# Three moves in the order of a transformer block's loop: inverse denominators, one layer norm, value copies

## The chip, the cores and the metric

The kernel runs on the 8 cores of one Trainium2 chip. Each core computes two of the 16 batches by itself; nothing passes between cores. The metric is the device time of one execution in microseconds, which is that of the slowest core. TensorE (PE) multiplies, VectorE (DVE), ScalarE (ACT) and GpSimd (POOL) do the rest, SyncE (SP) issues transfers.

## The reference

The input `x` is 16 batches of 512 tokens of 128 numbers, in float32. Three residual steps follow each other:

```
x = x + 0.5 * ffn(layernorm(x))     # 8 experts, the best 2 of each token
x = x + attn(layernorm(x))          # 16 heads of 64, causal, rotary on half of each head
x = x + 0.5 * ffn(layernorm(x))
```

The attention is the larger part: queries, keys and values of all heads by one weight, rotary turning of queries and keys, scores, softmax along the keys, the weighted sum of the values, and an output projection. The feed-forward part picks two of eight experts per token by a softmax over eight logits and multiplies the token by the picked experts' two weight matrices.

## The kernel before, in words

**Tiling.** A batch's 512 tokens are four tiles of 128. The 16 heads are worked off as 8 pairs, and one pair of one batch is a *period*: `p` runs from 0 to 7, and `b` (batch 0, then batch 1) outside it. Each engine has its own program, a `body` with this double loop, written out by hand in an order; semaphores tie the engines together. In period `p` TensorE makes the scores of pair `p` in three units (`UNITS`: the query tile 3; then tiles 2 and 0; then tile 1), for two heads `a` each. VectorE adds the causal mask and takes the maxima (`maxima`, L1130), ScalarE exponentiates and sums (`exps`, L779), TensorE turns the probabilities (`turn_probs`, L542), ScalarE copies them from the accumulator banks to SBUF (`copy_pt`, L791), and TensorE multiplies them by the values (`weigh_values`, L562), which for the last unit happens in the next period.

**Denominators.** `invert` (L1140, L1143) waits for the last exponentials of a pair, takes the reciprocal of their sums and spreads it over 128 columns. TensorE turns the result in the next period (`spread_den`, L575), ScalarE copies it (`copy_r`), VectorE multiplies the attention's output by it (`normalise`, L1155).

**Work for later periods, in slots.** In period `p` the queries and keys of pair `p + 2` are projected (`project`), turned by VectorE (`rotate`, L1089 and L1090: a product with the cosines and a shuffle) and finished by GpSimd (`sum_rotated`, L1298 and L1304). The table `EXTRAS` puts other units in slots `mid`, `post`, `end` and `late` of a period: `V` value products (ScalarE copies them, L769), `L` routing logits (ScalarE copies them, L724, VectorE ranks them, L973 and on), `Y` expert products (VectorE weighs them into `Z`, L1046; behind every second one GpSimd adds the experts up in four instructions, L1318 to L1328), `T` transposes of a normalised tile (L415), `O` output projections (VectorE adds them to the residual, L1187). `T1`, `L1`, `Y1` belong to the first feed-forward part, `T` to the attention, `T2`, `L2`, `Y2` to the last. A unit with shift 1 works ahead for the next batch and exists in batch 0 only, one with shift -1 works behind for the batch before and exists in batch 1 only. All these units share two accumulator banks, in turn: a unit waits until the reader of the unit two places before it in the order is done.

**Norms and gates** run on VectorE at places given by `VECTOR`: `S` statistics, `A` their use (`norm_apply`, L951 for the attention's norm, L945 for the others), `G` ranks, `P` gates (L1008 to L1030). GpSimd takes the inverse root in between (`norm_rstd`, L1289). The attention norm of batch 1 sits in period 5 of batch 0: `S` at place `b`, `A` at place `n`, and its transposes at `late`. Period 0 of batch 0 (`not started`) has an order of its own: there two further rotations follow `invert`.

The functions that the change touches and their callers:

Of the kernel before, what the change touches and what calls it, by code (L numbers as in the profile page):

```python
# [23 lines left out]
QT = S // P  # L24
NPAIR = H // 2
# [72 lines left out]
}  # L98


LOWER_WEIGHTS = {0: (2, 3), 1: (4,), 2: (5,)}


# [11 lines left out]
def extras(p, slot, first, last):  # L115
    own_values = FIRST_VALUES.get(slot, []) if first and p == 0 else []
    return own_values + [u for u in jobs(EXTRAS, p, slot, first, last)
                         if not (first and u[0] == "V" and u[1] == 0 and u[2] < QT)]
# [72 lines left out]
def build(nc, x, w_qkv, w_o, w_r, w_i, w_out, cos_q, sin_q, cos_k, sin_k, ident_d, rank_d, mask_d, out):  # L191
    outer = ExitStack()
    with outer:
# [23 lines left out]
        with ExitStack() as st:  # L217
# [8 lines left out]
            norms = Counts([u for u in order if u[0] in ("T", "T1", "T2")])  # L226
# [153 lines left out]
            with nc.Block() as block:  # L380
# [326 lines left out]
                def _(act):  # L707
# [63 lines left out]
                    def exps(b, p, u):  # L771

                        pair = pair_no(b, 0, p)
                        for a in range(2):

                            act.wait_ge(max_done, unit_no(pair, u, a) + 1)
                            for i in UNITS[u]:
                                cols = slice(PROB_AT[i], PROB_AT[i] + (i + 1) * P)
                                ex = act.activation(probs[:, a, cols], probs[:, a, cols], ACT.Exp, scale=-1.0,  # L779
                                                    bias=negmax[:, a, i:i + 1], accum_out=den[:, p % 2, i, a:a + 1])  # L780
                            ex.then_inc(exp_done, 1)

                    def copy_pt(b, sh, p, u, heads=(0, 1)):

                        pair = pair_no(b, sh, p)
                        for a in heads:

                            act.wait_ge(pt_ready, unit_no(pair, u, a) + 1)
                            for i in UNITS[u]:
                                of = unit_bank(pair, u, a)[:, SCORE_AT[i]:SCORE_AT[i] + (i + 1) * P]  # L790
                                cp = act.activation(probsT[:, a, 0:i + 1, i * P:(i + 1) * P],  # L791
                                                    of.rearrange("p (j c) -> p j c", c=P), ACT.Copy)
                            cp.then_inc(pt_copied, 1)
# [13 lines left out]
                    def run(units, b, first=False):  # L807
                        for kind, sh, i in units:
                            if kind[0] == "T":
                                high(kind[1:], b, sh)  # L810
                            elif kind[0] == "L":
                                copy_logits(kind[1:], b, sh)
                            elif kind == "V":
                                values(b, sh, i, first and sh == 0)
# [28 lines left out]
                    def body(b, first, last):  # L843
                        for p in range(NPAIR):
                            sh, pp = before(p)
                            nsh, pn = after(p, 1)
                            started = not (first and p == 0)

                            if started:
                                copy_pt(b, sh, pp, 2)  # L850
                            route_exps(b, p, "mid", first, last)
                            exps(b, p, 0)
                            run(extras(p, "mid", first, last), b, first)
                            if started:
                                exps(b, p, 1)
                                copy_pt(b, 0, p, 0)
                            else:
                                copy_pt(b, 0, p, 0)
                                exps(b, p, 1)
                            if started:  # L860
                                copy_r(b, sh, pp, first and p == 1)
                            run(extras(p, "post", first, last), b, first)
                            copy_pt(b, 0, p, 1, (0,))
                            exps(b, p, 2)
                            run(extras(p, "end", first, last), b, first)
                            copy_pt(b, 0, p, 1, (1,))
                            run(extras(p, "late", first, last), b, first)

# [19 lines left out]
                def _(dve):  # L888
# [195 lines left out]
                    def rotate(b, sh, p, n):  # L1084

                        r = pair_no(b, sh, p) % 3
                        o = bank_of("K" if n else "Q", b, sh, p)
                        swap = [(i + ROPE // 2) % ROPE for i in range(ROPE)]
                        dve.tensor_tensor(rot[:, r, n, :], o, tables[:, n, :], ALU.mult)  # L1089
                        dve.stream_shuffle(rot[:, r, n + 1, :], o, mask=swap).then_inc(shared_read_dve, 1)  # L1090
# [146 lines left out]
                    def body(b, first, last):  # L1237
                        for p in range(NPAIR):
                            sh, pp = before(p)
                            nsh, pn = after(p, 2)  # L1240
                            started, more = not (first and p == 0), not (last and nsh)

                            maxima(b, p, 0)
                            own(b, p, "a", first, last)
                            if not started:
                                rotate(0, 0, 1, 0)
                            elif more:
                                rotate(b, nsh, pn, 0)
                            run(extras(p, "mid", first, last), b)
                            maxima(b, p, 1)  # L1250
                            if started and more:
                                rotate(b, nsh, pn, 2)
                            own(b, p, "b", first, last)
                            own(b, p, "c", first, last)
                            own(b, p, "d", first, last)
                            maxima(b, p, 2)
                            run(extras(p, "post", first, last), b)
                            own(b, p, "n", first, last)
                            if started:
                                normalise(b, sh, pp, first)  # L1260
                            run(extras(p, "end", first, last), b)
                            own(b, p, "e", first, last)
                            invert(b, 0, p)
                            if not started:
                                rotate(b, nsh, pn, 0)
                                rotate(b, nsh, pn, 2)
                            own(b, p, "f", first, last)
                            run(extras(p, "late", first, last), b)

                    def epilogue():  # L1270
                        finish_attention(B - 1, NPAIR - 1)
# [10 lines left out]
                def _(pool):  # L1282
# [104 lines left out]
                    def body(b, first, last):  # L1387
                        for p in range(NPAIR):
                            started = not (first and p == 0)
                            nsh, pn = after(p, 2)  # L1390
                            more = not (last and nsh)
                            roots(b, p, "a", first, last)
                            if not started:
                                sum_rotated(0, 0, 1, 0)
                            elif more:
                                sum_rotated(b, nsh, pn, 0)
                            run(extras(p, "mid", first, last), b)
                            if started and more:
                                sum_rotated(b, nsh, pn, 2, lambda: roots(b, p, "b", first, last))
                            for n in LOWER_WEIGHTS.get(p, ()) if first else ():  # L1400
                                lower_weights(n)
                            if not (started and more):
                                roots(b, p, "b", first, last)
                            roots(b, p, "cd", first, last)
                            for slot in ("post", "end"):
                                run(extras(p, slot, first, last), b)
                            if not started:
                                sum_rotated(b, nsh, pn, 0)
                                sum_rotated(b, nsh, pn, 2)
                            run(extras(p, "late", first, last), b, last and p == NPAIR - 1)  # L1410
                            roots(b, p, "ef", first, last)
# [95 lines left out]
```

## Time and profile before

| | |
|---|---|
| three runs, median (lowest to highest) | 253.09 us (251.73 to 253.14) |
| the profiled execution, own time | 253.02 us |
| its span on the slowest core, core 0 | 251.2 us |
| spans of the other seven cores | 249.2 to 249.8 us |
| busy on core 0: TensorE, VectorE, ScalarE, GpSimd | 238.4 us (95%), 182.8 (73%), 158.6 (63%), 118.8 (47%) |
| granted TensorE clock | 1.00 (0.999 on two cores) |
| chain that ended last: TensorE, VectorE, ScalarE, GpSimd | 79%, 7%, 7%, 3% |

Times in the rows are microseconds from the span's start, on core 0 unless a group names another. The first period starts at about 34 us, period 5 of batch 0 at 101, batch 1 at 136, the closing part at 228. The median of the runs and the time of the profiled execution agree within 0.1 us.

### The profile page before, as it was taken

Reading aid. Unit: us, or ns where it says so; the run is one execution under the profiler, and the core shown is the slowest. Engines: PE = TensorE matmul, PEld = TensorE weight load, DVE = VectorE, ACT = ScalarE, POOL = GpSimd, SP = SyncE. Lnnn points to the kernel's source line nnn. Section 1 sums busy time; section 2 is a strip of 40 time slices with the busy share of each in tenths; the row PEclk is TensorE's granted clock in tenths of the full one; section 3 lists DMA queues with packets and bytes.
Section 4 is the critical chain, followed back from the end, with each engine's and each line's share of the span. In section 5 each row is a group of like instructions: output and inputs, shape, how many; then the busy total and the mean of one; then the engine's idle time right before and its main releaser. Section 6 shows DMA issues by size and latency. Waiting matters only on the chain.

```text
span 251.2 us, 4507 instructions; the slowest of 8 cores (249.2 to 251.2 us)
## 1 busy us (share of the span) xinstructions
PE 238.4 (95%) x1449; PEld 160.2 (64%) x1449; DVE 182.8 (73%) x621; ACT 158.6 (63%) x488; POOL 118.8 (47%) x114
## 2 busy tenths in 40 slices
PE   7999987799989999989999999899999999999995
PEld 6878755466555758555756575565667655765865
DVE  2675688786998894989575649796674996744694
ACT  2257238377757465576678766878668488584473
POOL 2113449594549757864361705443816070314434
PEclk9999999999999999999999999999999999999999
DMA  5991000000000000000000000000000000000011
GB/s 104 305 323 51 0 0 1 0 3 0 4 0 1 0 3 1 4 0 0 0 3 0 0 4 0 1 3 0 0 4 0 0 3 0 1 3 1 0 31 55
DMA packets 4343, 5.70 MB, mean 23 GB/s; under 512 B 608, under 2 KB 2912, under 8 KB 4192
## 3 DMA queue, kind: packets, MB, share of 16 engines
q1 hardware_dynamic: 3616, 5.18, 7.0%
q10 hardware_dynamic: 704, 0.24, 0.4%
q8 instruction: 12, 0.20, 0.3%
q14 instruction: 11, 0.09, 0.1%
HBM read 4.89 MB, written 0.52 MB: 22 GB/s over the span
## 4 chain that ended last, share of the span: by engine, by line
PE 79%; DVE 7%; ACT 7%; POOL 3%; issue 2%; DVEq 0%; POOLq 0%
PE banks L528 16%; PE banks L542 14%; PE banks L562 13%; PE banks L595 6%; PE banks L402 4%; PE banks L504 4%; PE banks L394 4%; PE banks L395 3%; PE banks L397 3%; ACT probs L779 3%; PE banks L508 3%; PE banks L505 3%; PE banks L575 2%; ACT probsT L791 2%; PE banks L415 2%
## 5 line engine op out<-in xcount | busy, mean ns | idle before, releaser
L779 ACT ACTIVATE probs<-probs,negmax 128x512 f32<-128x512 f32 (+3 forms) x128 | 70.5, 556 | 24.3 <-DVE negmax L1130 24.3
L1130 DVE CUSTOM_DVE_ANT_0 probs<-banks,causal 128x512 f32<-128x512 f32 (+3 forms) x128 | 56.0, 485 | 31.0 <-PE banks L528 30.8
L791 ACT ACTIVATE probsT<-banks 128x512 f32<-128x512 f32 (+3 forms) x128 | 48.6, 435 | 31.3 <-PE banks L542 31.0
L1298 POOL TENSOR_TENSOR rot<-rot,tables 128x512 f32<-128x512 f32 x30 | 38.8, 1292 | 59.4 <-DVE rot L1090 58.2
L542 PEld LDWEIGHTS banks<-ident,probs 128*128 128x128 f32 x320 | 34.9, 141 | 29.5 <-ACT probs L779 14.1
L528 PE MATMUL banks<-rot 64*128 64x512 f32 (+3 forms) x256 | 47.2, 468 | 1.7 <-ACT probsT L791 1.7
L542 PE MATMUL banks<-ident,probs 128*128 128x128 f32 x320 | 46.5, 280 | 0.0
L1304 POOL TENSOR_TENSOR rot<-rot 128x512 f32<-128x512 f32 x30 | 38.5, 1282 | 2.4
L562 PE MATMUL banks<-probsT,V 128*64 128x128 f32 (+3 forms) x256 | 38.2, 439 | 0.4 <-ACT probsT L791 0.4
L528 PEld LDWEIGHTS banks<-rot 64*128 64x128 f32 x256 | 20.8, 185 | 18.4 <-ACT probsT L791 8.7
L562 PEld LDWEIGHTS banks<-probsT,V 128*64 128x64 f32 x256 | 15.9, 136 | 13.7 <-issue 10.1
L779 ACT ACTIVATION_READ_ACCUMULATOR probs<-probs,negmax 128x1 f32 x128 | 24.6, 192 | 0.0
L1318 POOL TENSOR_TENSOR Z<-Z 128x512 f32<-128x512 f32 x8 | 10.2, 1274 | 25.8 <-DVE Z L1046 25.6
L1090 DVE STREAM_SHUFFLE rot<-banks 128x512 f32<-128x512 f32 x30 | 22.1, 737 | 0.0
L1089 DVE TENSOR_TENSOR rot<-banks,tables 128x512 f32<-128x512 f32 x30 | 20.6, 687 | 0.5 <-PE banks L508 0.5
L402 PE MATMUL banks<-zeros 128*128 128x512 f32 x57 | 17.9, 455 | 1.3 <-POOL zeros L1368 1.3
L504 PE MATMUL banks<-xT_hi,W_hi 128*128 128x512 f32 x32 | 15.2, 475 | 0.9 <-issue 0.9
L595 PEld LDWEIGHTS banks<-WoT,OT 128*128 128x128 f32 x128 | 15.1, 192 | 1.0 <-issue 0.8
L595 PE MATMUL banks<-WoT,OT 128*128 128x128 f32 x128 | 15.7, 276 | 0.0
L402 PEld LDWEIGHTS banks<-zeros 128*128 128x128 f32 x57 | 11.9, 220 | 3.8 <-POOL zeros L1368 1.3
L394 PE MATMUL banks<-M_hi,xT_hi 128*128 128x512 f32 x32 | 13.9, 434 | 0.0
L397 PE MATMUL banks<-M_hi,xT_lo 128*128 128x512 f32 x32 | 12.8, 398 | 0.3 <-DVE xT_lo L965 0.3
(102 smaller groups left out, 339.2 us busy)
## 6 DMA issues: line engine op xcount, KB each, us to landing
wn<-in_L_attn_W_qkv_dram SPq DMA_DIRECT2D x1, 1024.0 KB, 10.3
probsT<-in_L_ffn_Wi_dram SPq DMA_DIRECT2D x2, 256.0 KB, 5.8
probsT<-in_L_ffn_Wo_dram SPq DMA_DIRECT2D x2, 256.0 KB, 7.5
wn<-in_L_attn_W_qkv_dram SPq DMA_DIRECT2D x1, 512.0 KB, 12.2
WoT<-in_L_attn_W_o_dram SPq DMA_DIRECT2D x1, 512.0 KB, 12.3
tables<-in_cos_q_dram SPq DMA_DIRECT2D x1, 256.0 KB, 9.7
tables<-in_sin_q_dram SPq DMA_DIRECT2D x1, 256.0 KB, 10.2
tables<-in_cos_k_dram SPq DMA_DIRECT2D x1, 256.0 KB, 10.3
```

Source lines behind the costliest of these rows:

```text
L394: pe.matmul(o, l_hi, r_hi, start=True, stop=False)
L402: pe.matmul(o, zeros[:, 0:P], zeros[:, :], start=True, stop=True)
L504: pe.matmul(o, W_hi[:, w, cols], xT_hi[""][:, :], start=True, stop=False)
L528: mm = pe.matmul(unit_bank(pair, u, a)[:, at:at + n], rot[OWN[a], r, 0, q], rot[OWN[a], r, 2, 0:n], start=(i == UNITS[u][0]), stop=(i == U ...
L542: mm = pe.transpose(unit_bank(pair, u, a)[:, to:to + P], probs[:, a, at:at + P], ident[:, :])
L562: mm = pe.matmul(banks[a * DK:(a + 1) * DK, O_BANK, j * P:S], V[:, j, hd * DK:(hd + 1) * DK], probsT[:, a, j, j * P:S], start=(j == QT - 1 ...
L595: mm = pe.matmul(o[:, i * P:(i + 1) * P], OT[:, p, i * P:(i + 1) * P], WoT[:, p, :], start=(p == pairs[0] and (i == 0 or last and i == QT ...
L779: ex = act.activation(probs[:, a, cols], probs[:, a, cols], ACT.Exp, scale=-1.0, bias=negmax[:, a, i:i + 1], accum_out=den[:, p % 2, i, a: ...
L791: cp = act.activation(probsT[:, a, 0:i + 1, i * P:(i + 1) * P], of.rearrange("p (j c) -> p j c", c=P), ACT.Copy)
L1130: mx = dve.tensor_tensor_reduce(probs[:, a, cols], unit_bank(pair, u, a)[:, at:at + (i + 1) * P], causal[:, S - (i + 1) * P:S], -1.0, 3e38 ...
L1298: pool.tensor_tensor(rot[:, r, n + 1, :], rot[:, r, n + 1, :], tables[:, n + 1, :], ALU.mult).then_inc(sin_done, 1)
L1304: pool.tensor_tensor(rot[:, r, n, :], rot[:, r, n, :], rot[:, r, n + 1, :], ALU.add).then_inc(qk_sum, 1)
```

## The change

Four moves, all of them in the order of one engine's program:

- **VectorE, inverse denominators.** `invert` runs behind the `late` units of its period instead of ahead of them. Two periods keep the old place: the first of all (`not started`) and the last of all (`closing`).
- **VectorE, attention norm.** In period 5 of batch 0 (`NORM_PAIR`) the statistics run ahead of the key rotation. Place `n` moves ahead of the last unit's maxima; only period 5 of batch 0 has work at it.
- **GpSimd.** In that period it takes the root first, then waits until all four tiles are normalised, and only then finishes the rotated keys.
- **ScalarE.** The `end` units (value products 4 and 6 in periods 0 and 1 of both batches, the logits `L1` in period 1 of batch 0 and `L2` in period 4 of batch 1) are copied ahead of the last unit's exponentials.

```diff
+NORM_PAIR = 5
...
             copy_pt(b, 0, p, 1, (0,))
+            run(extras(p, "end", first, last), b, first)
             exps(b, p, 2)
-            run(extras(p, "end", first, last), b, first)
             copy_pt(b, 0, p, 1, (1,))
...
+            opens_norm = p == NORM_PAIR and not last
             maxima(b, p, 0)
...
             maxima(b, p, 1)
             if started and more:
+                if opens_norm:
+                    own(b, p, "b", first, last)
                 rotate(b, nsh, pn, 2)
-            own(b, p, "b", first, last)
+            if not opens_norm:
+                own(b, p, "b", first, last)
             own(b, p, "c", first, last)
             own(b, p, "d", first, last)
+            own(b, p, "n", first, last)
             maxima(b, p, 2)
             run(extras(p, "post", first, last), b)
-            own(b, p, "n", first, last)
             if started:
                 normalise(b, sh, pp, first)
             run(extras(p, "end", first, last), b)
             own(b, p, "e", first, last)
-            invert(b, 0, p)
+            closing = last and p == NPAIR - 1
+            if closing or not started:
+                invert(b, 0, p)
             if not started:
                 rotate(b, nsh, pn, 0)
                 rotate(b, nsh, pn, 2)
             own(b, p, "f", first, last)
             run(extras(p, "late", first, last), b)
+            if not (closing or not started):
+                invert(b, 0, p)
...
             run(extras(p, "mid", first, last), b)
-            if started and more:
+            if p == NORM_PAIR and not last:
+                roots(b, p, "b", first, last)
+                pool.wait_ge(xn_done, norms("T", b, 1) * QT)
+                sum_rotated(b, nsh, pn, 2)
+            elif started and more:
                 sum_rotated(b, nsh, pn, 2, lambda: roots(b, p, "b", first, last))
```

## Rows read from the trace of the kernel before

**Rows 1.** Timeline, periods 2 and 3 of batch 0: start, duration, instruction, [idle before].

```profile
73.45 0.20 DVE L1140 RECIPROCAL inv_den<-den 128x8 f32<-128x8 f32 x1 [0.21 <-ACT probs L779]
74.03 1.28 DVE L1046 TENSOR_TENSOR Z<-banks,gate 128x512 f32<-128x512 f32 x2
...
74.82 0.47 PE L504 MATMUL banks<-xT_hi,W_hi 128*128 128x512 f32 x1 [0.91 <-issue]
...
80.65 1.08 ACT L791 ACTIVATE probsT<-banks 128x512 f32<-128x512 f32 x2
...
81.41 0.70 PE L528 MATMUL banks<-rot 64*128 64x256 f32 x4
```

**Rows 2.** Timeline, the norm before the loop, periods 5 and 6.

```profile
24.85 1.11 DVE L951 TENSOR_SCALAR xn<-X,meanvar,rstd 128x128 f32<-128x128 f32 x4 [1.14 <-POOL rstd L1289]
...
105.71 0.69 DVE L1089 TENSOR_TENSOR rot<-banks,tables 128x512 f32<-128x512 f32 x1
...
106.96 0.30 DVE L926 BATCH_NORM_STATS2 stats<-X 128x6 f32<-128x128 f32 x1
...
108.70 1.02 POOL L1289 TENSOR_TENSOR rstd<-var_eps,minus_half 128x4 f32<-128x4 f32 x1
...
110.15 1.78 DVE L951 TENSOR_SCALAR xn<-X,meanvar,rstd 128x128 f32<-128x128 f32 x4
...
111.30 1.00 PE L415 MATMUL banks<-ident,xn 128*128 128x128 f32 x4 [0.86 <-DVE xn L951]
...
111.57 0.65 ACT L791 ACTIVATE probsT<-banks 128x384 f32<-128x384 f32 x2
...
113.65 0.68 DVE L1130 CUSTOM_DVE_ANT_0 probs<-banks,causal 128x512 f32<-128x512 f32 x1
...
120.32 0.70 PE L528 MATMUL banks<-rot 64*128 64x256 f32 x4
```

**Rows 3.** Timeline, batch 1, end of period 1 and period 2.

```profile
161.22 0.66 PE L415 MATMUL banks<-ident,xn 128*128 128x128 f32 x4 [0.38 <-ACT V L769]
...
169.22 1.05 ACT L791 ACTIVATE probsT<-banks 128x512 f32<-128x512 f32 x2
```

**Rows 4.** Batch 1: timeline of VectorE, period 4; TensorE's waits, 206 to 218 us.

```profile
194.67 0.18 DVE L973 TENSOR_REDUCE top<-logit 128x4 f32<-128x32 f32 x1 [0.96 <-ACT logit L724]
...
PE banks L528 <- ACT probsT L791: 0.5, 2, 0.3
```

**Rows 5.** Timeline, end of period 0 of batch 0.

```profile
43.03 0.53 ACT L779 ACTIVATE probs<-probs,negmax 128x256 f32<-128x256 f32 x1
...
43.79 0.39 PE L397 MATMUL banks<-W_hi,xT_lo 128*128 128x512 f32 x1
44.17 0.20 DVE L1140 RECIPROCAL inv_den<-den 128x8 f32<-128x8 f32 x1 [0.79 <-ACT probs L779]
44.22 0.60 ACT L769 ACTIVATE V<-banks 128x512 f32<-128x512 f32 x1
44.41 0.43 DVE L1143 COPY inv_wide<-inv_den 128x512 f32<-128x512 f32 x1
45.36 0.69 DVE L1089 TENSOR_TENSOR rot<-banks,tables 128x512 f32<-128x512 f32 x1 [0.53 <-PE banks L508]
46.76 0.66 PE L415 MATMUL banks<-ident,xn 128*128 128x128 f32 x4 [0.74 <-DVE rot L1090]
```

**Rows 6.** Timeline, end of period 3 of batch 0: GpSimd's adds and the inverse.

```profile
85.08 1.27 POOL L1318 TENSOR_TENSOR Z<-Z 128x512 f32<-128x512 f32 x1 [1.11 <-DVE Z L1046]
85.39 1.24 DVE L1143 COPY inv_wide<-inv_den 128x512 f32<-128x512 f32 x1
...
87.84 0.45 POOL L1328 TENSOR_TENSOR X<-X,Z 128x128 f32<-128x128 f32 x1
```

**Rows 7.** Timelines of VectorE, period 2: core 0, then core 1.

```profile
69.27 1.31 DVE L1025 TENSOR_TENSOR chosen<-expo,taken 128x32 f32<-128x32 f32 x1
...
68.64 0.19 DVE L1025 TENSOR_TENSOR chosen<-expo,taken 128x32 f32<-128x32 f32 x1
```

## The prediction

> **What bounds the kernel now.** I read the page's busy line and slices first: TensorE is busy 95% of the span at full clock, VectorE 73%, ScalarE 63%. The loop is bound by TensorE, so a change of order on the other engines is worth only what TensorE waits. I therefore read its waits next. In the loop there are few: one in batch 0 before period 3 [rows 1], one before the transposes of the attention norm in period 5 [rows 2], one before a transpose in batch 1's period 1 [rows 3], two for ScalarE's copies in batch 1 [rows 4], and two in period 0 before banks that VectorE still reads, of which one is shown [rows 5]. The timeline of each stretch, engine beside engine, then says what would be late next.
>
> A period works as a chain that repeats: maxima (VectorE), exponentials (ScalarE), transposes, ScalarE's copy, and only then are banks free for the scores of the last tiles. In period 3 the maxima start at 75.3 (the end of the Z pair), the copy 5.35 later at 80.65, and TensorE's scores at 81.41, 0.76 behind the copy's start [rows 1]. TensorE's arrival was nearly as late as the copy. So time saved ahead of this chain is kept only if the maxima start earlier too. That is the test for each gain below.
>
> **Value copy ahead of the exponentials, batch 0, period 0: a cost.** The copy needs TensorE's product, whose last matmul runs to 44.18, and starts at 44.22; the exponentials now run before that, from 43.03 to 44.14 [rows 5]. Behind the copy (0.60) they run from about 44.8 to 45.9. The first period keeps its inverse ahead of the rotations: VectorE's reciprocal waits for these exponentials (44.17 now, 45.9 then), with the copy behind it it takes 0.20 + 0.43, and the rotation that starts at 45.36 can start at 46.5. TensorE's transpose waits for just that rotation, at 46.76 [rows 5]. Everything behind it, value product, second rotation and the next period, moves by the same amount: **+1.1**. Nothing covers it: VectorE's 0.53 of idle before the rotation is already taken off. Bounds 0.9 to 1.2, by how the copy and the reciprocal overlap.
>
> **The same move elsewhere.** In batch 1's period 1 the copy lets TensorE's turn start 0.38 sooner [rows 3]. But the cast of the turned tile then queues behind the exponentials and the second value copy, and the inverse now stands between VectorE's low part and the next maxima, so the maxima come about 0.2 later than now. ScalarE's copy at 169.22 follows its exponentials without idle time [rows 3], so the 0.38 is given back: **0** (bounds -0.4 and +0.2). Routing logits (period 1 of batch 0, period 4 of batch 1) also move ahead. VectorE's ranking waits for that copy, 0.96 idle before 194.67 [rows 4], and starts about 0.7 sooner; the following maxima are ScalarE- and VectorE-bound, and two waits of 0.5 together stand at the end of that chain [rows 4]. They hold in part the plain delay from a transpose to its copy, so I take half: **-0.3** (bounds 0 and -0.5). In batch 0 some 0.4 of it reaches period 2, used next. The other value copies only delay exponentials that have room.
>
> **Inverse behind the late units, batch 0.** At the end of period 2 VectorE waits 0.21 for exponentials, inverts (73.45), and only at 74.03 reads the expert banks that TensorE waits 0.91 for [rows 1] (the row names only "issue"; by the order of the units the query projection needs the bank of the first Z product). With the pair first, it starts at 73.24, or 72.8 with the 0.4 above, and the 0.91 is gone. But the end of that pair is what starts GpSimd's adds. In period 3 the inverse's copy began under such an add (85.08 for 1.27) and took 1.24, where it takes 0.43 at 44.41 [rows 6, 5]: it came out just behind that add, not behind the last of the chain of adds, at 88.29 [rows 6]. In the new order the copy is issued some 0.1 behind the start of GpSimd's first add, so it takes 1.2 too. The maxima then start at 72.8 + 1.2 + 0.24 + 1.2 = 75.45 against 75.3 now, and the scores of the last tiles at 81.6 against 81.41: **+0.2**. Bounds: -0.9 if the copy is not held, +0.6 without the 0.4. Period 3 ends with the same pattern against the last add (87.84 for 0.45 [rows 6]): its maxima start 0.3 late, which delays one rotation and the bank that TensorE wants next: **+0.1** (bounds 0 and 0.4). In the other periods the inverse falls behind the residual addition and delays maxima by 0.2, which ScalarE's idle time hides; that cover gone, each would cost those 0.2.
>
> The Trainium skill says of the SBUF ports (SBUF — State Buffer, "Who interferes with whom") that VectorE's copies and GpSimd exclude each other, and that the one that starts second waits for the whole instruction of the first. By that rule the move of the inverse trades one wait for another, as the row at 85.39 has it; without it this part would be worth -0.9.
>
> **The attention norm, batch 0, period 5.** Now: rotation at 105.71, statistics at 106.96, root on GpSimd from 108.70 (1.02), and the normalising at 110.15, which takes 1.78 beside a GpSimd addition and 1.11 where GpSimd waits, at 24.85 [rows 2]. New: statistics at 105.7, root over 2.76 later (1.74 + 1.02 as now) at 108.5, with the rotation (1.25) in between; normalising from 108.7 to 109.8. TensorE wants it at 110.44 and waits 0.86, and the transposes take 1.00 instead of 0.66 (46.76) [rows 2, 5]: up to 1.2 gained. GpSimd's wait holds back one rotary addition by some 1.3 and nothing else until its rotations of the next period; its reader is period 7. The maxima that now follow the normalising start 0.4 late and still precede ScalarE's exponentials.
>
> Then what is late next: the cast of the turned tile. ScalarE is busy with copies until 112.22 (111.57 + 0.65) [rows 2] however early the tile is, so the cast ends at 112.8. VectorE's low part (about 0.6) and the inverse (0.6) put the next maxima at 114.0, against 113.65 now [rows 2]. By the chain of period 3 the scores of the last tiles then come at 114.0 + 5.35 + 0.76 = 120.1 against 120.32 now [rows 2]. Of 1.2 only 0.2 survives by this sum; a little more, as period 6 has no expert adds: **-0.4** (bounds -0.2 and -1.2), nearer to the chain's end.
>
> **Sum.** +1.1 + 0 - 0.3 + 0.2 + 0.1 - 0.4 = +0.7 on the profiled execution's 253.02, which is 0.07 below the median of the three runs: **253.7**. No DMA is moved, and SP's queue is untouched.
>
> **Spread of the runs.** The profiled core lost a draw in period 2: its second small gate product waited 1.31 behind GpSimd, that of core 1, the same line, 0.19 [rows 7]. The other seven cores show no wait of 0.91 and end 1.4 to 2 earlier, and one of the three runs is 1.36 faster. The change leaves this draw as it is.
>
> **Rivals.** (a) *The gains are kept*: the copy of the inverse is not held, or the chains have more room than I read. Then -0.9 (period 3), -1.2 (norm), -0.4, -0.5 and +1.1 give -1.9: 251.1. For it: every wait removed is on TensorE. Against it: 80.65 and 169.22 start without idle time. Chance 0.13. (b) *No core loses the draw* in most runs: 253.7 - 1.36 = 252.3. For it: the spread of the runs; against it: three of four executions lie high, and nothing ahead of the draw changes its phase. Chance 0.15. (c) *Slower*: the inverse's copy at the end of period 2 waits for GpSimd's whole chain of adds, 85.08 to 88.29 or 3.2 long [rows 6], instead of the first. That puts period 3's maxima 1.9 later with no slack left, 255.6. It decides if that copy lasts over 1.5; the row at 85.39, out after one add, speaks against it. Chance 0.09. (d) *The early copy in period 0 costs nothing*, as it would if the first inverse were not ahead of the rotations: 252.6. The diff keeps it ahead, so 0.03.
>
> My forecast, no change that can be told, has 0.6; its own range is 252.9 to 254.5. The range from 251.4 to 255.0 leaves out most of (a) and (c). Some 1% (2.5 us) is what a measurement of this kernel can tell: faster by more 0.07 (what (a) holds together with the draw of (b), and the far end of (a)), slower by more 0.08 ((c), mostly), the rest 0.85.
>
> **What would show it.** Right: in period 0 the value copy before the exponentials, the rotation at about 46.5 and the first long scores about 1.1 later; TensorE's wait for expert banks in period 3 gone, an inverse copy of about 1.2 there, and a wait or a late start of the last scores instead; normalising of 1.1 with GpSimd idle, no wait before those transposes, a short one before the next query projection. Wrong: inverse copies of 0.43 throughout, period 6 starting and ending over 1 us earlier, or period 0 unchanged in length.

## The result, and the profile after

The changed kernel takes **255.15 us** (median of 20 executions, 252.92 to 257.91) where the kernel before took 252.94 beside it: a ratio of 1.0072 with an interval of 1.0051 to 1.0093. That is slower by 0.7%, inside the 1% that the forecast counted as no change. (The 257.91, and one execution of the kernel before at 285.72, count as slow and are left out of the ratio.) The forecast was 253.7, with 252.9 to 254.5 as its own range: the median lies above that range. The forecast had the sign of the sum and most of its terms, and it lacked the largest.

The profiled execution took 254.12 us. Its view by core, span and mean granted TensorE clock:

```profile
core 0: 252.0 us, clock 0.993
core 1: 250.1 us, clock 1.000
...
core 3: 252.3 us, clock 0.993
...
core 5: 250.0 us, clock 1.000
```

Before, one core stood out, at a full clock: the one that had lost the draw [rows 7]. Now four cores stand out (0, 2, 3 and 4, at 251.5 to 252.3), and all four have a lower mean clock; the other four end at 250.0 to 250.3. The page of core 3 says where, in its forty slices of 6.3 us (busy tenths of TensorE, then its granted clock in tenths):

```profile
PE   7899987699999999999999999998999999999995
...
PEclk9999999889999999999999999999999999999999
```

The clock is down in the eighth and ninth slice, 44 to 57 us. That is where period 0 of batch 0 ends, the place of [rows 5].

**How far each stretch moved.** The starts of TensorE's scores, less the start of the first, show what each period gained or lost against core 1 of the kernel before, which had won the draw. Core 5 of the changed kernel shows the change alone, core 3 the change with the lower clock:

```
first or last scores of    before, us   core 5    core 3
period 1, first               48.24      +1.08     +1.75
period 1, last                56.32      +1.09     +2.58
period 3, first               71.43      +1.04     +2.55
period 3, last                79.50      +1.19     +2.72
period 5, last               106.81      +1.18     +2.71
period 6, first              110.32      -0.20     +1.33
period 6, last               118.39      +0.73     +2.29
batch 1, period 2, first     159.88      +0.14     +1.70
batch 1, period 2, last      167.95      +0.89     +2.45
batch 1, period 6, last      211.45      +0.63     +2.20
batch 1, period 7, last      222.39      +0.62     +2.19
```

Core 5 ends 0.62 later, the sum that was predicted as +0.7. Core 3 has lost another 1.5 by the end of period 1, keeps it, and sets the time. Core 0, which lost the clock and the draw as well, stands at +3.33 at the same place; it ends 0.3 before core 3 only because its first scores start 1.39 sooner (32.50 and 33.89 us).

**Period 0.** The timeline of core 0 of the changed kernel (start, duration, instruction, [idle before]), ScalarE, VectorE, TensorE:

```profile
43.01 0.60 ACT L770 ACTIVATE V<-banks 128x512 f32<-128x512 f32 x1 [1.06 <-PE banks L398]
43.50 0.50 ACT L780 ACTIVATE probs<-probs,negmax 128x256 f32<-128x256 f32 x1
...
44.62 0.20 DVE L1141 RECIPROCAL inv_den<-den 128x8 f32<-128x8 f32 x1 [2.45 <-ACT probs L780]
...
45.20 0.68 DVE L1090 TENSOR_TENSOR rot<-banks,tables 128x512 f32<-128x512 f32 x1
...
46.58 0.66 PE L416 MATMUL banks<-ident,xn 128*128 128x128 f32 x4 [1.77 <-DVE rot L1091]
...
47.80 0.50 PE L395 MATMUL banks<-W_hi,xT_hi 128*128 128x512 f32 x1 [0.56 <-DVE rot L1091]
...
48.69 2.08 PE L529 MATMUL banks<-rot 64*128 64x512 f32 x4
```

The copy stands ahead of the exponentials, VectorE's reciprocal waits 2.45 for them, and TensorE waits 1.77 for the rotation where it waited 0.74 [rows 5]: the chain is the predicted one. (This core's first scores stand at 32.50, where they stood at 33.72 in the trace before, so its 45.20 for the rotation is 46.42 counted as there; 46.5 was predicted.) The last row is what was not predicted. Four scores of this shape take 1.13 at full clock (period 3 of this core, at 73.42), and here 2.08. The clock in stretches of 2 us (stretch, length, TensorE's busy time and matmuls, granted clock, DMA share, GB/s), core 3, then core 5:

```profile
46.00:48.00 2.00, 0.21 (x2) 1.00 0.00 0
48.00:50.00 2.00, 1.44 (x6) 0.77 0.00 0
50.00:52.00 2.00, 2.00 (x6) 0.50 0.00 0
52.00:54.00 2.00, 2.00 (x12) 0.88 0.00 0
...
50.00:52.00 2.00, 2.00 (x13) 1.00 0.00 0
```

A granted clock of 0.50 is the lower of its two levels, 1.2 GHz instead of 2.4: in the same 2 us core 3 gets through 6 matmuls, core 5 through 13. On both TensorE had been idle for 1.8 and, after four transposes, for another 0.56 to 0.57. Some cores fell behind this pair of waits and some did not.

**Periods 2 and 3, core 0.** VectorE, GpSimd, TensorE:

```profile
74.13 1.27 DVE L1047 TENSOR_TENSOR Z<-banks,gate 128x512 f32<-128x512 f32 x2
...
75.54 1.49 DVE L1144 COPY inv_wide<-inv_den 128x512 f32<-128x512 f32 x1
...
75.48 1.27 POOL L1327 TENSOR_TENSOR Z<-Z 128x512 f32<-128x512 f32 x1 [2.61 <-DVE Z L1047]
...
74.90 0.47 PE L505 MATMUL banks<-xT_hi,W_hi 128*128 128x512 f32 x1
...
70.24 1.31 DVE L1026 TENSOR_TENSOR chosen<-expo,taken 128x32 f32<-128x32 f32 x1
...
82.80 0.49 PE L529 MATMUL banks<-rot 64*128 64x256 f32 x2 [1.24 <-ACT probsT L792]
```

TensorE's 0.91 before the query projection [rows 1] is gone. The inverse copy now starts 0.06 behind GpSimd's first add and takes 1.49: it ends 0.28 behind that add. This core also lost the draw, as core 0 did before [rows 7], and pays for it at another place: 1.24 before the scores of the last tiles. On core 5, which won it, the copy takes 1.50 just the same; the cores that win have no wait of 0.91 to lose.

**The attention norm and batch 1's period 1**, core 0; the first nine rows are batch 0, periods 5 and 6, the last three batch 1, periods 1 and 2:

```profile
110.02 1.12 DVE L952 TENSOR_SCALAR xn<-X,meanvar,rstd 128x128 f32<-128x128 f32 x4
...
111.27 1.28 POOL L1307 TENSOR_TENSOR rot<-rot,tables 128x512 f32<-128x512 f32 x1 [1.28 <-DVE xn L952]
...
111.66 0.60 PE L416 MATMUL banks<-ident,xn 128*128 128x128 f32 x4
...
112.23 1.13 PE L529 MATMUL banks<-rot 64*128 64x512 f32 x4
...
113.48 0.61 ACT L721 ACTIVATE xT_hi<-banks 128x512 fp32r<-128x512 f32 x1
...
114.23 0.47 PE L505 MATMUL banks<-xT_hi,W_hi 128*128 128x512 f32 x1 [0.29 <-ACT xT_hi L721]
...
114.19 0.69 DVE L966 TENSOR_TENSOR xT_lo<-banks,xT_hi 128x512 fp32r<-128x512 f32 x1 [1.77 <-ACT xT_hi L721]
...
115.37 0.68 DVE L1131 CUSTOM_DVE_ANT_0 probs<-banks,causal 128x512 f32<-128x512 f32 x1
...
121.23 0.70 PE L529 MATMUL banks<-rot 64*128 64x256 f32 x4
...
161.60 0.60 PE L416 MATMUL banks<-ident,xn 128*128 128x128 f32 x4
...
165.08 0.68 DVE L1131 CUSTOM_DVE_ANT_0 probs<-banks,causal 128x512 f32<-128x512 f32 x1
...
170.95 0.70 PE L529 MATMUL banks<-rot 64*128 64x256 f32 x4 [0.66 <-ACT probsT L792]
```

The normalising takes 1.12 beside a waiting GpSimd (1.78 before, [rows 2]) and TensorE no longer waits for it: its 0.86 is gone and the four transposes take 0.60. The cast of the turned tile, though, starts 1.82 behind the transposes, VectorE's low part waits 1.77 for it, the inverse follows, and the next maxima stand 3.14 behind the first scores of period 6 (115.37 and 112.23), where they stood 1.41 behind them (113.65 [rows 2] and 112.24). Of 1.38 gained, 0.93 goes back within the period. In batch 1 the 0.38 [rows 3] is gone too, and a wait of 0.66 for the copy stands at the end of the period.

### The profile page after: what moved, and what is told of

Same layout as the page of the kernel before. It is cut to its first block, busy times and chain, and to the rows that moved or that the text cites. A ratio compares the mean times of both kernels' runs of the same rounds, so it can differ in the third digit from the quotient of the medians.

```text
span 252.3 us, 4507 instructions; the slowest of 8 cores (250.0 to 252.3 us)
## 1 busy us (share of the span) xinstructions
PE 238.7 (95%) x1449; PEld 159.6 (63%) x1449; DVE 180.9 (72%) x621; ACT 159.2 (63%) x488; POOL 118.9 (47%) x114
## 4 chain that ended last, share of the span: by engine, by line
PE 64%; DVE 13%; ACT 10%; issue 5%; POOL 3%; DMA 3%; SPq 1%; DVEq 0%; POOLq 0%
PE banks L529 14%; PE banks L543 12%; PE banks L563 10%; PE banks L596 6%; ACT probs L780 5%; DVE probs L1131 4%; PE banks L395 4%; DMA probsT<-in_L_ffn_Wo_dram 3%; PE banks L398 3%; PE banks L396 3%; ACT probsT L792 3%; PE banks L505 2%; PE banks L403 2%; DVE rot L1091 2%; PE banks L509 2%
## 5 line engine op out<-in xcount | busy, mean ns | idle before, releaser
L529 PE MATMUL banks<-rot 64*128 64x512 f32 (+3 forms) x256 | 48.1, 474 | 2.4 <-ACT probsT L792 2.2
L403 PE MATMUL banks<-zeros 128*128 128x512 f32 x57 | 16.9, 436 | 1.3 <-POOL zeros L1377 1.3
L770 ACT ACTIVATE V<-banks 128x512 f32<-128x512 f32 x16 | 9.5, 602 | 6.3 <-PE banks L398 6.3
```

Source lines behind the costliest of these rows:

```text
L403: pe.matmul(o, zeros[:, 0:P], zeros[:, :], start=True, stop=True)
L529: mm = pe.matmul(unit_bank(pair, u, a)[:, at:at + n], rot[OWN[a], r, 0, q], rot[OWN[a], r, 2, 0:n], start=(i == UNITS[u][0]), stop=(i == U ...
```

## The experiments

Theory "clock": the change's own sum is what core 5 shows, and the rest is TensorE's lower clock behind its longer wait in period 0. Rivals: the exposed copy of the inverse (rival (c) of the prediction, in part), or the norm's wait on GpSimd. In the text below a shift is that of scores against core 1 of the kernel before, as in the table, on a core with a full clock unless a fallen one is named.

**The first copy put back** (changed kernel, period 0 alone in the old order):

```diff
-run(extras(p, "end", first, last), b, first)
+if started:
+    run(extras(p, "end", first, last), b, first)
 exps(b, p, 2)
+if not started:
+    run(extras(p, "end", first, last), b, first)
```

> The changed kernel with one part undone: in the first period alone the value copy stands behind the exponentials again. Theory 'clock': the early copy costs 1.1 us of waiting and, because TensorE then stands idle for 1.8 instead of 0.7 before its transposes, a stretch at 1.2 GHz on some cores, some 1.4 more on the slowest. Undone, the granted clock is 1.00 on all cores between 44 and 56 us, TensorE's wait before the transposes is 0.7 again, and the time is 0.4 below the kernel before: ratio 0.996 to 1.000, about 252.5. Theory 'draw': the clock has nothing to do with this copy; what is left over comes from VectorE losing its draw against GpSimd in period 2 more often. Then only the 1.1 goes, some cores still show 1.2 GHz near 50 us, and the ratio is 1.002 to 1.004.

252.73 us against 253.48 of the kernel before on the same chip, ratio 0.9966 (0.9938 to 0.9993). TensorE's wait before the transposes, core 0:

```profile
46.85 0.66 PE L416 MATMUL banks<-ident,xn 128*128 128x128 f32 x4 [0.73 <-DVE rot L1094]
```

The granted clock between 44 and 56 us is 1.00 on all eight cores, period 0 is as long as before (shift +0.01), and the end comes 0.47 sooner. The moves of the inverse and of the norm are still in, so neither rival is what loses. Against the whole change (1.0072) this one copy is worth 1.06%, by estimate 2.7 us (the two ratios were taken on different chips), of which its chain explains 1.08. On the chip of this run and of the next ones marked * some cores also show 0.81 between 18 and 36 us, ahead of their first scores and so in no shift; the kernel before has the same mean clock there on some cores (0.987 to 0.989).

**The clock held up** * (changed kernel, four products with zeros in TensorE's wait):

```diff
 if not started:
     project(b, nsh, pn)
+    pe.wait_ge(shared_read_act, shared.read["act"]("V", 0, 0, 0))
+    keep_warm(banks[:, O_BANK, :], 4)
```

> The changed kernel, with four products of zeros (0.4 us each, results unused) put into TensorE's wait of 1.8 us at the end of the first period. Theory 'clock': the first period stays 1.1 longer, but no core falls to 1.2 GHz behind it; the time is that of the undisturbed cores, ratio 1.001 to 1.004, about 253.5. Theory 'draw': the granted clock still falls on some cores, or it doesn't and the time stays at a ratio of 1.006 to 1.009.

253.87, ratio 1.0011 (0.9988 to 1.0033). TensorE's timeline, then two stretches with the clock, core 0:

```profile
45.53 1.09 PE L403 MATMUL banks<-zeros 128*128 128x512 f32 x4
47.48 0.66 PE L416 MATMUL banks<-ident,xn 128*128 128x128 f32 x4 [0.86 <-DVE rot L1094]
...
48.00:50.00 2.00, 1.44 (x7) 1.00 0.03 8
50.00:52.00 2.00, 2.00 (x13) 1.00 0.00 0
```

The delay of the chain is untouched (+1.06 at the first scores of period 1), the wait is cut to 0.86, the clock between 44 and 56 us stays at 1.00 on every core of the profile, and 0.6% of the time is gone. So the two costs of the copy are apart: 1.06 for the chain, and the clock's. This shows what removes the fall, not which part of the idle time starts it: the wait of 0.56 behind the transposes is in every one of these kernels, and none has 1.8 without it. The Trainium skill says (TensorE: Matmul & The Clock Gate, "What's actually happening") that the lower clock is the default and that activity is what releases it; the trace agrees, 0.50 behind idle time on some cores and 1.00 where the gap was filled. Single executions on this chip still have a core with a mean clock of 0.992 or 0.993: one of 11 with the copy put back, two of 12 with the wait filled, three of 34 of the kernel before. A like loss may thus occur now and then without the early copy; where in the kernel it lay, no profile shows.

**How deep the fall goes.** In all 20 executions of the changed kernel at least one core has a mean clock of 0.993 or less. Where the lowest core has 0.992 or 0.993 (9 of them) the times are 252.92 to 254.6, where it has 0.986 or 0.987 they are 255.14 and more. Two further profiles show where the second step comes from, one of the changed kernel itself and one of the three copies' move alone:

> The changed kernel once more, to see where a core loses a second share of the clock: in 11 of 20 executions the lowest core has a mean clock of 0.986 or 0.987, twice the loss of the 0.993 seen at 48 to 54 us. Theory 'longer': the same stretch lasts twice as long, 48 to 58 us at 0.5, and costs 2.8 to 3.0 there. Theory 'two places': 1.4 at 48 to 54 us and another 1.4 in a second stretch behind a later wait, for which the 1.24 before 82.8 us on a core that lost the draw and the closing part are the candidates. If no core shows 0.987 or less, it stays open.

> The three copies' move alone once more, for the same question: here the lowest core had 0.986 in 3 of 6 executions. 'Longer': one stretch of 48 to 58 us at 0.5. 'Two places': a second stretch apart from the first.

Both have it (255.23 and 255.34 us, in single executions). Core 6 of the first, at 0.986:

```profile
48.00:50.00 2.00, 1.43 (x6) 0.60 0.00 0
50.00:52.00 2.00, 2.00 (x6) 0.50 0.00 0
52.00:54.00 2.00, 2.00 (x8) 0.50 0.00 0
54.00:56.00 2.00, 2.00 (x11) 0.69 0.03 8
```

No other stretch of the loop is below 0.97 on that core, nor on core 3 of the other. So it is the same fall, lasting longer: the shift goes from +1.74 to +3.85 within period 1, and 2.8 of it is the clock's, where core 3 above paid 1.5. Theory "longer" holds. Why one core recovers sooner than another, and which cores fall at all, no run here shows.

**The three parts alone**, each put into the kernel before; the edits are those of the change. The ScalarE copies:

> The kernel before with the value and logit copies ahead of the exponentials alone. Theory 'clock': the first period is 1.1 us longer on every core and some cores fall to 1.2 GHz near 50 us; later, 0.4 at batch 1's period 1 that is kept here, as the inverse does not stand between the tile's low part and the maxima, and 0.3 from the logits in batch 1's periods 4 to 6: undisturbed cores 0.4 later than before, the slowest core 1.4 more; ratio 1.003 to 1.008. If the 0.3 in batch 1's periods 5 and 6 was the work of the inverse and not of the logits, period 6 shows no shift here. Theory 'draw': no fall of the clock, ratio 1.000 to 1.002.

255.12, ratio 1.0072 (1.0039 to 1.0104): as much as the whole change loses. In the profile four cores have 0.993, core 4 with 0.50 from 50 to 52 us; in none of the 12 executions of the kernel before that this ratio uses does any core fall under 0.998. On a core with a full clock the shifts are +1.05 in period 0, -0.59 before batch 1's period 2 and all of that back by its end, -0.27 in batch 1's period 6. That nothing of the 0.59 is kept is a miss, as 0.4 was expected to stay with the inverse out of the way. TensorE's last scores of batch 1's period 6, core 1 of the kernel before, then core 5 of the changed kernel:

```profile
211.45 0.70 PE L528 MATMUL banks<-rot 64*128 64x256 f32 x4 [0.19 <-ACT probsT L791]
...
212.15 0.70 PE L529 MATMUL banks<-rot 64*128 64x256 f32 x4
```

This wait of 0.19 is most of the -0.27; the longer one 5 us ahead of it stays (0.27 before, 0.26 after, and 0.26 with the copies alone).

The inverse denominators *:

> The kernel before with the move of the inverse denominators alone. By the sum: TensorE's wait for expert banks in period 3 is gone on a core that loses the draw, the copy of the inverse at the end of period 2 takes 1.2 to 1.5 behind GpSimd's first add, and the scores of the last tiles in period 3 start no earlier, or up to 0.6 later since the earlier ranking is missing here: ratio 1.000 to 1.002. If GpSimd's whole chain of adds held the copy, it would take over 3 us and the ratio would be 1.006 or more. If the move frees TensorE as meant, the ratio is 0.996 to 0.998.

254.92, ratio 1.0054 (1.0029 to 1.0078): a miss, as 1.000 to 1.002 was expected. Shifts of +0.43 in period 3, +0.18 around the attention norm, +0.54 at the end of batch 1's period 2 and -0.25 in batch 1's period 6, +0.89 in all; the median rose by 1.44, so some 0.5 of that stays open. VectorE, core 4:

```profile
73.28 1.51 DVE L1143 COPY inv_wide<-inv_den 128x512 f32<-128x512 f32 x1
```

Alone the move costs more than in company. In period 3 +0.43 here is +0.15 in the whole change: the early copies cover some of it, by the prediction the logits' (it had +0.6 "without the 0.4"). In batch 1 the early copy does: 0.6 gained and 0.75 lost there make the +0.15 of the whole change.

The attention norm *:

> The kernel before with the attention norm's part alone (statistics and their use ahead, GpSimd waiting), the inverse ahead of the late units as before. The wait of 0.9 and the slow transposes in period 5 go, 1.4 together. Theory 'inverse in between': the inverse between the tile's low part and the next maxima is what gives the gain back in period 6; with it ahead, the maxima start where they did or 0.1 earlier, and 0.5 to 0.8 is kept: ratio 0.996 to 0.998. Theory 'cast': the cast of the turned tile behind ScalarE's copies gives the gain back wherever the inverse stands: 0.3 to 0.5 kept, ratio 0.998 to 0.999.

252.76, ratio 0.9970 (0.9946 to 0.9995). Period 6 starts 1.39 sooner, of which 0.56 is left at the end: the one part that pays. By the expectation's numbers this spoke for the inverse in between; the last experiment will show the cast to be the larger share.

**The order mended** (the first experiment, and VectorE's inverse ahead of the `late` units where these are transposes, between the two where they are expert products):

```diff
-if closing or not started:
+late = extras(p, "late", first, last)
+turning = any(u[0] in ("T", "T2") for u in late)
+adding = [u[0] for u in late] == ["Y1", "Y1"]
+if closing or not started or turning:
     invert(b, 0, p)
...
-run(extras(p, "late", first, last), b)
-if not (closing or not started):
+run(late[:1] if adding else late, b)
+if not (closing or not started or turning):
     invert(b, 0, p)
+if adding:
+    run(late[1:], b)
```

> The changed kernel without the early copy in the first period, and with the inverse ahead of the late units in the two periods that end with transposes (batch 0's 5, batch 1's 1) and between the two expert products at the end of period 2. Theory 'inverse in between': the inverse copy at the end of period 2 takes 0.43, as GpSimd's adds start behind it; TensorE keeps 0.6 in period 6 of batch 0 and 0.3 in period 2 of batch 1; with 0.25 in batch 1's period 6 the undisturbed cores end 1.1 earlier than before: ratio 0.994 to 0.997. Theory 'cast': the gains are given back wherever the inverse stands, ratio 0.997 to 0.999.

250.84, ratio 0.9907 (0.9881 to 0.9933). VectorE at the end of period 2, core 4:

```profile
71.08 0.69 DVE L1050 TENSOR_TENSOR Z<-banks,gate 128x512 f32<-128x512 f32 x1
...
71.91 0.43 DVE L1147 COPY inv_wide<-inv_den 128x512 f32<-128x512 f32 x1
72.25 0.68 DVE L1050 TENSOR_TENSOR Z<-banks,gate 128x512 f32<-128x512 f32 x1
```

The first product frees TensorE's bank, the inverse follows before GpSimd has anything to add, and its copy takes 0.43. Period 3 loses nothing, the norm keeps 0.58 of 1.38, the end comes 0.91 sooner, and all cores end between 248.4 and 249.1. The ratio is below both expected ranges, as most of the draw's 1.3 went too (see below); of the 0.59 gained before batch 1's period 2 nothing is kept, where 0.3 was expected. On another chip the same kernel took 250.95, ratio 0.9924 (0.9907 to 0.9942):

> The kernel with the better order once more, on the chip of the kernel with the early transposes, so that the two can be compared: ratio 0.989 to 0.993 to the kernel before by either theory.

**The draw taken away.** GpSimd's addition beside the gate products is made to wait for them, first on top of the mended order, then alone in the kernel before:

```diff
 elif started and more:
+    for place in "b":
+        for unit, sh in jobs(VECTOR, p, place, first, last):
+            if unit[0] == "P":
+                pool.wait_ge(gate_done, routes("L" + unit[1:], b, sh))
     sum_rotated(b, nsh, pn, 2, lambda: roots(b, p, "b", first, last))
```

> As the kernel with the better order, and GpSimd waits for the gates of periods 2 (batch 0) and 5 (batch 1) before it finishes the keys, so that VectorE's small products have no draw to lose. Theory 'draw' for the spread of the runs: the gate products take 0.2 on every core, no core has the late maxima of period 2, and the slowest core comes 1 us nearer to the others: 0.3 to 0.5% below the kernel with the better order, ratio 0.990 to 0.994, and a narrower spread. If the spread comes from elsewhere, the two kernels are the same within 0.2%.

> The kernel before with GpSimd's wait for the gates alone. If the spread of 1.4 us among executions of the kernel before comes from VectorE's draw in period 2: TensorE's wait for expert banks in period 3 is gone on all cores, the median falls to the lower end of the runs before, ratio 0.994 to 0.997. If it comes from elsewhere: 0.999 to 1.001.

Alone it gives 251.77, ratio 0.9951 (0.9932 to 0.9971), with no core of the profile 1.3 behind the others at the scores, so the draw did set the time of the kernel before. On top it gives 250.88, ratio 0.9910 (0.9886 to 0.9933), no better than the mended order: a miss. VectorE's gate product with GpSimd held back, in the kernel before (core 0), and the same product in the mended order on a core that lost the draw (core 5, second chip), with the scores behind it:

```profile
67.50 0.19 DVE L1025 TENSOR_TENSOR chosen<-expo,taken 128x32 f32<-128x32 f32 x1
...
68.97 1.31 DVE L1029 TENSOR_TENSOR chosen<-expo,taken 128x32 f32<-128x32 f32 x1
...
80.47 0.70 PE L529 MATMUL banks<-rot 64*128 64x256 f32 x4 [0.18 <-ACT probsT L792]
```

The lost draw still costs VectorE 1.3, but at the scores only 0.26 of it arrives, where the kernels before and after pay 1.3: with the first product ahead of a short inverse, the chain of period 3 seems to have the room. Little was left to take away. The Trainium skill says (SBUF — State Buffer, "Who interferes with whom") that a VectorE instruction with two inputs in SBUF contends with a GpSimd instruction that reads SBUF; the gate product is one, and the rows agree, 1.31 beside GpSimd's addition and 0.19 with GpSimd waiting.

**The cast let through** (mended order, and the four transposes of the attention norm in slot `end` instead of `late`; ScalarE then casts ahead of the last unit's exponentials, and VectorE's low part comes sooner too):

```diff
-    (5, 'late'): [('T', 1, 0), ('Y2', -1, 0)],
+    (5, 'end'): [('T', 1, 0)],
+    (5, 'late'): [('Y2', -1, 0)],
```

> The kernel with the better order, with the transposes of batch 0's period 5 moved from the last place of the period to the place between the two heads' last transposes; ScalarE's cast then stands ahead of the last exponentials, and VectorE's low part ahead of the inverse. Theory 'cast': what gave the norm's gain back is that the cast queues behind ScalarE's exponentials and copies; cast earlier, TensorE's query projection waits for nothing, the next maxima start 0.6 or more earlier, and of the 1.4 gained in period 5 some 1.1 to 1.4 is kept at the end of period 6 instead of 0.6: 0.5 to 0.8 below the kernel with the better order, ratio to the kernel before 0.986 to 0.990. Rival: the exponentials, now behind the cast, are late for the next period's first turn of probabilities and the gain goes there: the same as the kernel with the better order, 0.990 to 0.992, or slower.

250.21, ratio 0.9902 (0.9880 to 0.9924), on the chip where the mended order had 250.95: 0.74 less, as expected, though the ratio is a hair above the expected 0.990. ScalarE's cast, VectorE's next maxima and TensorE's next query projection, core 0:

```profile
108.66 0.61 ACT L722 ACTIVATE xT_hi<-banks 128x512 fp32r<-128x512 f32 x1
...
110.85 0.68 DVE L1135 CUSTOM_DVE_ANT_0 probs<-banks,causal 128x512 f32<-128x512 f32 x1
...
110.48 0.48 PE L506 MATMUL banks<-xT_hi,W_hi 128*128 128x512 f32 x1
```

The cast starts 0.74 behind the transposes instead of 1.82, the projection waits for nothing, and of the 1.38 gained before period 6, 1.28 is still there at its end. This version beats both kernels, the one before by 2.6 us.

## Why the prediction was right or wrong

- **Period 0, the chain: right.** +1.1 predicted, +1.08 on core 5, with the reciprocal, the rotation and TensorE's wait as described.
- **Period 0, the same step's next sentence: wrong, and this is the miss that counts.** "Everything behind it" was to move "by the same amount", +1.1 and at most 1.2, which took TensorE to run on as before after its wait. The view by stretch shows 1.2 GHz behind it on some cores, for 1.5 or 2.8 us more, and the slowest core sets the time. With the copy put back the fall and the delay are gone from the profile, with the wait filled the fall alone; that is shown. Why these cores and not others, and which of the two waits starts it, stays open. The time of 255.15 can be put together as an estimate: 252.94, less the draw of 1.3, if another core than the slowest carries it, plus 0.62, plus 2.8, makes 255.1. The three executions at 256.08 to 256.65 would fit a core with the longer fall and the lost draw together; no profile has one. That the forecast is no more than 1.5 below the median is in part luck: it stands on the time of a core that had lost the draw, and the core that set the time in both profiles of the changed kernel had won it.
- **Same move, batch 1 period 1: right in kind.** The gain was 0.59 on TensorE, not 0.38, and it became +0.15, inside the bounds. The inverse, which the prediction put among the causes, is only that last 0.15: with the copies alone, and in the mended order, where it stands ahead, all 0.59 is given back too.
- **Logits: right in size, not in the reading of the waits.** -0.27 came, also with the copies alone; -0.3 was predicted. But the inverse alone (-0.25) and GpSimd's wait alone (-0.26) each give it too, and together they give no more. The early logits seem to be one of several ways to remove one wait. The prediction halved two waits of 0.5 together; the rows show one of them gone, 0.19, and the other as it was.
- **Inverse, periods 2 and 3: right, with a mis-sized term.** +0.2 predicted; +0.15 measured on core 5, which won the draw, and +0.02 on core 0, which lost it (1.31 where it lost 1.29 before) and for which the sum was made. The copy took 1.49 to 1.51 instead of 1.2, as it begins nearly with the add. By the prediction's own sum 0.3 more for the copy would have made +0.5, so the nearness is in part luck. At the end of period 3 it took 0.50, and nothing was lost (predicted +0.1).
- **Norm: right.** -0.4 predicted, -0.45 kept; the prediction's rows gave 0.2, and the rest was a judgement. The gain on arrival was 1.38 instead of 1.2. The reason for its loss, the cast queued on ScalarE, is shown by the last experiment, in which transposes, cast and low part move together and 1.28 is kept. The inverse behind the transposes had only a small part: the mended order, which has it ahead, keeps 0.58.
- **The draw: right.** One core lost it again, in the profile, and without the draw the kernel before is 0.5% faster. That its price depends on the room in period 3 was not seen.
- **Rivals.** (a) fell: the gains were given back where the prediction said. (b) fell: the draw was lost again, by one core in the profile and by two in the second profile of the changed kernel; in both a core that had won it ended last. (c) fell: the copy came out 0.28 behind GpSimd's first add, not behind its last, though it lasted the 1.5 that (c) named as its mark. (d) fell by 1.08. The slower side came by a way that no rival held.

## What to carry to other kernels

When a step lengthens a wait of TensorE, look at what stands beside that wait, and at the granted clock behind it on every core. Here a wait that grew from 0.7 to 1.8, with another of 0.56 close behind, cost the clock as well, and more than the wait itself, on some cores and not on others; a kernel timed by its slowest core paid in all 20 executions. A gain at one wait is kept only if the next engine in the chain has the value sooner as well: here most of the norm's gain was lost in ScalarE's queue, and moving the transposes, and the cast with them, kept it. A VectorE copy that took 0.43 ahead of the instruction that sets GpSimd going took 1.5 behind it.

## What the runs showed of the hardware

- The granted clock fell to 0.50 behind waits of 1.77 and 0.56 with 0.6 of transposes between them, and not behind 0.73 and 0.56, nor behind 0.86 and 0.56. Of the cores that fell, core 3 of the first profile was back at full clock by 54 us, core 6 of the second profile of the changed kernel by 56; core 5 of the first did not fall behind waits of the same length.
- A 128x32 product of VectorE beside a GpSimd addition takes 0.19 or 1.31 in the same program. In the kernel before even core 1, which won the draw, has one product of 1.29 and one of 1.07 beside the one of 0.19; the core that lost it has three long ones (1.31, 1.31, 1.27). None, one or two of the eight cores lose it in a profile. With GpSimd waiting all three products take 0.19 or 0.20 on all eight.
- A copy that takes 0.43 alone takes 1.49 where it begins 0.06 behind a GpSimd addition of 1.27 (core 0 of the changed kernel), and ends 0.28 behind it.
